# Where the rows of a stacked attention operand stand: three apart, or side by side

## The chip, the cores and the metric

The kernel runs on one core of one Trainium2 chip. The metric is device microseconds of one execution. A core has a matrix engine (TensorE, PE in the rows; its weight loads are PEld), a vector engine (VectorE, DVE), a scalar engine (ScalarE, ACT), GpSimd (POOL) and SyncE (SP), which here does nothing but issue DMAs. The engines run side by side and wait for each other on semaphores. All DMAs of the core share 16 DMA engines. On-chip memory (SBUF) has 128 partitions; a DMA into it names partitions and bytes within them.

## The reference

Four transformer layers over x of 8 sequences of 256 rows of 256 numbers, all in float32, with 16 heads of 16 numbers each. Each layer is conditioned on a vector of each sequence. The layers differ in details: layer 1 is causal, layer 2 has no feed-forward part. Layer 3, cut to what matters:

```
h = layernorm(x, g1, be1) * (1 + scale_msa) + shift_msa
q, k, v = split(h @ Wqkv + bqkv)            # 16 heads of 16
attn = softmax(q @ k.T * scale)             # per head, 256 x 256
x = x + gate_msa * ((attn @ v) @ Wproj + bproj)
h = layernorm(x, g2, be2) * (1 + scale_mlp) + shift_mlp
x = x + gate_mlp * (gelu(h @ W1 + b1) @ W2 + b2)
```

## The kernel before

The work is 32 steps: 4 layers of 8 sequences, one step for each sequence of each layer. Steps overlap by an order written out by hand in one function per engine (`step(g)`). In step g, TensorE does the second half of the scores of g, the values of g, the projection and feed-forward part of the step before (c), the q, k and v products of the step after (a), and the first half of a's scores. So in each step there is a point where TensorE first needs the scores' operands of a (`score(a, 0)`), in order with everything else. In steps 1 to 16 and 25 to 31 the step before has a feed-forward part, and in steps 0 and 17 to 24 it has none; the two kinds of step have different orders.

The scores need more than TensorE's fast float32 form gives, so q and k are each split into a high part and a low part, and the product of one head is q_hi k_hi + q_hi k_lo + q_lo k_hi. The kernel gets these three in one matrix product by stacking them along the contraction: 3 parts x 2 heads x 16 numbers = 96 rows. `q_stack` holds for each head its own 3 x 16 rows with zeros in the other head's rows; `k_stack` holds for each pair of heads all 96 rows. Two more rows (96 and 97, "max rows") of q_stack carry the running maximum for the transposed scores, which contract 98 rows.

The parts are computed by ScalarE (q_hi, k_hi) and VectorE (q_lo, k_lo) in another arrangement, so they pass through DRAM: SyncE writes four tiles of 256 KB each to `qk_dram` (`spill`, line 327), and reads them back into the stacks (`stack`, lines 333 to 344): six transfers of 128 KB into q_stack (three parts times even and odd heads, 16 partitions each) and three of 256 KB into k_stack (32 partitions each). Every run of bytes in them is 1 KB. In the kernel before, part `quad` of contraction row r stands on partition 3 r + quad: a q transfer writes 16 partitions that are three apart (a reach of 46 partitions), a k transfer 32 that are three apart (a reach of 94).

SyncE's queue in a step is, in this order: the four spills, the nine stack transfers of a, the load of `par_sb` (512 KB, read by 128 partitions, line 360), then in steps with a feed-forward part before them the max rows of g's second half and of a's first half (`max_rows`, line 278, transfers of 8 KB). In the other steps ScalarE issues the max rows. TensorE waits for the nine stack transfers at `score(a, 0)` (line 1160; the product is line 1174) and for the max rows at `score_t(g, 4)` (line 1196; the product is line 1202), which stands behind `score(a, 0)` and four products of the feed-forward part in one kind of step, and just ahead of `score(a, 0)` in the other. The first stack is also waited for in the prologue: by TensorE before its first scores, and by SyncE itself before the second stack (line 401).

Of the kernel before, what the change touches and what calls it, by code (L numbers as in the profile page):

```python
# [11 lines left out]
HD = D // H  # L12
# [13 lines left out]
KB = 3 * 2 * HD  # L26
# [75 lines left out]
def cond_seq_blocks(nc, x, cond_t, vecs, rows, ada, weights, out):  # L102
# [7 lines left out]
    with ExitStack() as ctx:  # L110
        def sb(name, shape, dt=F32):
            return ctx.enter_context(nc.sbuf_tensor(name, shape, dt))
# [4 lines left out]
        def sem(name):  # L117
            return ctx.enter_context(nc.semaphore(name))
# [26 lines left out]
        q_stack = [sb(f"q_stack{i}", [P, H, N]) for i in range(2)]  # L145
        k_stack = [sb(f"k_stack{i}", [P, PAIRS, N]) for i in range(2)]
# [58 lines left out]
        q_spill, k_spill, stack_ld = sem("q_spill"), sem("k_spill"), sem("stack_ld")  # L205
# [27 lines left out]
        def wait(eng, s, value):  # L233

            if not isinstance(value, int) or value > 0:
                eng.wait_ge(s, value)
# [54 lines left out]
        def _(sp):  # L291
# [37 lines left out]
            def rows_of(a, part):  # L329

                return qk_dram[a.par, part].rearrange("t (j r) n -> r (t j) n", j=4)

            def stack(a):
                wait(sp, q_spill, a.count(32, 32))
                for quad, part in enumerate((0, 0, 1)):
                    for e in range(2):

                        r0 = 3 * e * HD + quad
                        src = rows_of(a, part)[e * HD:(e + 1) * HD]
                        dst = q_stack[a.par][r0:r0 + 3 * HD - 2:3].rearrange("r (p e) n -> r p e n", e=2)[:, :, e, :]  # L340
                        sp.dma_start(dst, src).then_inc(stack_ld, 16)
                wait(sp, k_spill, a.count(32, 32))
                for quad, part in enumerate((2, 3, 2)):
                    sp.dma_start(k_stack[a.par][quad:quad + KB - 2:3], rows_of(a, part)).then_inc(stack_ld, 16)

            def step(g):
                a, c, done = g.ahead(1), g.back(1), g.back(2)
                mlp = c.exists and HAS_MLP[c.layer]
                if inputs_of(a):
                    spill(a)  # L350
                    stack(a)
                if g.reg is None:
                    wait(sp, x2_done, done.count(1, 1))

                sp.wait_ge(par_st, 16 * (g.layer + 1))
                src = par_dram[g.layer].rearrange("b r d -> b (r d)")[bass.ds(g.seq, 1) if g.reg is not None else slice(g.seq, g.seq + 1)]
                sp.dma_start(par_sb[g.par][:].rearrange("p r d -> p (r d)"),  # L360
                             src.rearrange("b n -> (b n)").partition_broadcast(P)).then_inc(par_ld, 16)
                if done.exists and done.layer == LAYERS - 1:
                    store(done)
                if mlp:
                    max_rows(sp, g, 1)
                if a.exists and HAS_MLP[g.layer]:
                    max_rows(sp, a, 0)
# [28 lines left out]
            sp.wait_ge(q_filled, 2)  # L396
            sp.wait_ge(kv_filled, 4)
            stack(Step(0))
            store_rows(0)
            spill(Step(1))  # L400
            sp.wait_ge(stack_ld, 144)
            stack(Step(1))
            sp.wait_ge(max_ld, 32)
            next_modulation(1)
# [1053 lines left out]
```

## Time and profile before

| | us |
|---|---|
| median of three runs | 1228.14 |
| lowest and highest | 1225.58, 1232.09 |
| the profiled execution's own time | 1228.14 |
| its span, first to last instruction | 1226.3 |
| TensorE busy in the span | 1133.3 (92%) |
| VectorE, ScalarE, GpSimd busy | 794.1, 553.9, 180.2 |
| mean granted TensorE clock | 0.973 of full |

The 1.8 us between span and time lie outside what the profile sees. The busy share of TensorE is an average over stages with different limits, and its weight loads overlap its products. The DMA share in a window is the mean busy share of the 16 DMA engines. "Landing" of a DMA is counted from the start of its issue to its last completion.

### The profile page before, as it was taken

How to read it: one execution, taken by the hardware profiler on the slowest of the kernel's cores; microseconds unless marked ns; L12 is line 12 of the kernel's file. 1: busy time of each engine (PE TensorE's matmuls, PEld its weight loads, DVE VectorE, ACT ScalarE, POOL GpSimd, SP SyncE). 2: the span in 40 equal slices, each digit the busy share in tenths (PEclk: the TensorE clock that was granted, in tenths of full speed). 3: DMA queues.
4: the chain of work that ended last, by engine and by line, in shares of the span. 5: the costliest groups of instructions: out<-in, count | busy, mean ns of one | idle time of the engine just before them, and what ended most of it. 6: DMA issues, size and time to landing. Idle time of an engine off the chain costs nothing.

```text
span 1226.3 us, 22713 instructions
## 1 busy us (share of the span) xinstructions
PE 1133.3 (92%) x7796; PEld 866.3 (71%) x7796; DVE 794.1 (65%) x1861; ACT 553.9 (45%) x1120; POOL 180.2 (15%) x290
## 2 busy tenths in 40 slices
PE   6799999999999999999999988888888999999995
PEld 4567777777787888878787655555555777777765
DVE  6566677766566556655567657777678666766642
ACT  1234555554553344444454424444444455554451
POOL 5010110110112111010110011111112211011010
PEclk9689999999999999999999979999899999999998
DMA  7622333222344233311333313333344233312300
GB/s 263 206 67 85 105 105 105 63 67 78 105 148 158 62 105 105 105 48 57 103 105 109 108 29 113 115 115 113 98 152 128 79 113 113 105 62 69 104 28 17
DMA packets 102706, 123.09 MB, mean 100 GB/s; under 512 B 8992, under 2 KB 96032, under 8 KB 101600
## 3 DMA queue, kind: packets, MB, share of 16 engines
q1 hardware_dynamic: 102048, 121.73, 31.7%
q8 instruction: 48, 0.79, 0.3%
q10 hardware_dynamic: 576, 0.30, 0.1%
q14 instruction: 34, 0.28, 0.1%
HBM read 85.16 MB, written 35.78 MB: 99 GB/s over the span
## 4 chain that ended last, share of the span: by engine, by line
PE 72%; DVE 10%; DMA 7%; issue 4%; ACT 4%; SPq 2%; ACTq 1%; POOL 0%; DVEq 0%; POOLq 0%
PE dense L1149 13%; PE dense L1135 9%; PE s_bank L1174 9%; PE st_bank L1202 8%; PE dense L1080 8%; PE o_bank L1224 7%; DMA q_stack<-max_t 5%; DVE neg_max L780 4%; PE o_bank L1109 3%; PE o_bank L1059 2%; PE o_bank L1095 2%; PE o_bank L1231 2%; PE s_bank L1186 2%; PE s_bank L1178 1%; DVE xn L759 1%
## 5 line engine op out<-in xcount | busy, mean ns | idle before, releaser
L780 DVE TENSOR_REDUCE neg_max<-s_bank 128x2 f32<-128x512 f32 (+1 forms) x512 | 325.8, 651 | 110.0 <-PE s_bank L1174 61.1
L599 ACT ACTIVATE probs<-st_bank 128x512 f32<-128x512 f32 (+1 forms) x512 | 263.8, 568 | 279.1 <-PE st_bank L1202 206.2
L1174 PE MATMUL s_bank<-k_stack,q_stack 96*128 96x256 f32 (+1 forms) x1024 | 248.8, 328 | 7.8 <-DVE neg_max L780 2.2
L1202 PE MATMUL st_bank<-q_stack,k_stack 98*128 98x512 f32 (+1 forms) x512 | 204.6, 468 | 15.6 <-DMA q_stack<-max_t 14.6
L1174 PEld LDWEIGHTS s_bank<-k_stack,q_stack 96*128 96x128 f32 x1024 | 176.4, 197 | 58.4 <-issue 24.6
L1149 PE MATMUL dense<-w_sb,hid 128*128 128x256 f32 x768 | 202.9, 383 | 0.0
L437 POOL TENSOR_TENSOR veps<-mv,eps_c 128x2 f32<-128x2 f32 x65 | 12.7, 195 | 1009.7 <-DVE mv L753 987.7
L1224 PE MATMUL o_bank<-probs,v_aug 128*32 128x256 f32 (+1 forms) x2048 | 133.2, 378 | 19.9 <-ACT v_aug L539 15.6
L1149 PEld LDWEIGHTS dense<-w_sb,hid 128*128 128x128 f32 x768 | 131.1, 191 | 10.5 <-issue 0.4
L1080 PE MATMUL dense<-ht,w_sb 128*128 128x256 f32 x512 | 128.1, 390 | 4.7 <-DVE row_out L739 3.5
L1202 PEld LDWEIGHTS st_bank<-q_stack,k_stack 98*128 98x128 f32 x512 | 93.0, 195 | 52.4 <-DMA q_stack<-max_t 19.5
L587 ACT ACTIVATE hid<-dense,vec 128x256 f32<-128x256 f32 x192 | 80.4, 470 | 100.7 <-PE dense L1135 100.7
L1135 PE MATMUL dense<-ht,w_hi 128*128 128x256 f32 x384 | 116.1, 302 | 4.4 <-DVE ht_lo L870 4.1
L845 DVE COPY o_sb<-o_bank 128x256 f32<-128x256 f32 x128 | 53.4, 417 | 93.0 <-PE o_bank L1224 91.0
L1224 PEld LDWEIGHTS o_bank<-probs,v_aug 128*32 128x32 f32 x2048 | 55.3, 110 | 78.0 <-issue 28.4
L1080 PEld LDWEIGHTS dense<-ht,w_sb 128*128 128x128 f32 x512 | 96.5, 196 | 18.7 <-issue 3.6
L1135 PE MATMUL dense<-ht_lo,w_hi 128*128 128x256 f32 x384 | 109.2, 284 | 0.0
L1135 PE MATMUL dense<-ht,w_lo 128*128 128x256 f32 x384 | 109.2, 284 | 0.0
L1135 PEld LDWEIGHTS dense<-ht,w_hi 128*128 128x128 f32 x384 | 74.1, 193 | 14.1 <-DVE ht_lo L870 12.4
L1135 PEld LDWEIGHTS dense<-ht_lo,w_hi 128*128 128x128 f32 x384 | 74.1, 193 | 0.0
L1135 PEld LDWEIGHTS dense<-ht,w_lo 128*128 128x128 f32 x384 | 73.9, 192 | 0.0
L1095 PE MATMUL o_bank<-w_sb,ht 128*128 128x256 f32 x256 | 65.9, 381 | 0.0
(114 smaller groups left out, 1402.4 us busy)
## 6 DMA issues: line engine op xcount, KB each, us to landing
q_stack<-qk_dram SPq DMA_DIRECT2D x192, 128.0 KB, 2.9
k_stack<-qk_dram SPq DMA_DIRECT2D x96, 256.0 KB, 4.1
par_sb<-par_dram SPq DMA_DIRECT2D x32, 512.0 KB, 5.7
qk_dram<-q_hi SPq DMA_DIRECT2D x32, 256.0 KB, 2.2
qk_dram<-q_lo SPq DMA_DIRECT2D x32, 256.0 KB, 2.2
qk_dram<-k_hi SPq DMA_DIRECT2D x32, 256.0 KB, 2.2
qk_dram<-k_lo SPq DMA_DIRECT2D x32, 256.0 KB, 2.1
w_sb<-w SPq DMA_DIRECT2D x3, 1280.0 KB, 9.5
```

The costliest lines, as they stand in the source:

```text
L587: ins = nc.scalar.activation(hid[:, 2 * i + k], src[:, k], ACT.Gelu, bias=col(l, "b1", 2 * i + k))
L599: nc.scalar.activation(probs[p % 4][:, kt, :, q0:N], src, ACT.Exp, scale=SCORE_SCALE[l]).then_inc(p_sb, 1)
L780: nc.vector.tensor_reduce(neg_max[:, qt, 2 * p:2 * p + 2], split3(bank[:])[:, :, 0:k1], AX.X, ALU.max, negate=True).then_inc(s_max, 1)
L845: nc.vector.tensor_copy(o_sb[q % 2][:], o_bank[q % 2][:, 0:N]).then_inc(o_copy, 1)
L1080: ins = mm(dense[bank][:, t * N:(t + 1) * N], w_qkv(a.layer, kt, c0, c0 + P), ht1[:, kt], start=kt == 0, stop=kt == KT - 1)
L1095: ins = mm(o_bank[1][:, t * D:(t + 1) * D], ht1[:, kt, t * P:(t + 1) * P], w_qkv(a.layer, kt, 2 * D, 3 * D), start=kt == 0, stop=kt == KT - 1)
L1109: ins = mm(o_bank[0][:, t * D:(t + 1) * D], ao_t[:, kt, t * P:(t + 1) * P], w_o(c.layer, kt), start=kt == 0, stop=kt == KT - 1)
L1135: ins = mm(dense[(i + 1) % 2][:, k * N:(k + 1) * N], w, h.bitcast(F32R), start=n == 0, stop=n == len(terms) - 1)
L1149: ins = mm(dense[1][:, t * D:(t + 1) * D], hid[:, j, t * P:(t + 1) * P], w_2(c.layer, j), start=j == 0, stop=j == FT - 1)
L1174: ins = mm(bank[:, e * N:e * N + k1], q_stack[g.par][0:KB, 2 * p + e, qt * P:(qt + 1) * P].bitcast(F32R), k_stack[g.par][0:KB, p, 0:k1].bi ...
L1202: ins = mm(bank[:, :, q0:N], k_stack[g.par][0:KM, p, kt * P:(kt + 1) * P].bitcast(F32R), q_stack[g.par][0:KM, 2 * p:2 * p + 2, q0:N].bitca ...
L1224: ins = mm(o_bank[q % 2][32 * j:32 * j + 32, q0:N], v_aug[g.par][:, kt, 4 * q + j, :], pr[:, kt, j % 2, q0:N], start=kt == 0, stop=kt == T ...
```

## The change

The rows of each part now stand side by side: part `quad` fills partitions 32 quad to 32 quad + 31, the even head in the first 16 and the odd head in the next 16. The q transfers therefore write 16 adjacent partitions each and the k transfers 32 adjacent ones. Rows of q and k are moved alike, so the contraction sums the same 96 products in another order. Number, order, sizes and run lengths of all DMAs are the same, and so are the instructions of all engines; only the destination partitions differ.

```
                 for quad, part in enumerate((0, 0, 1)):
                     for e in range(2):
-
-                        r0 = 3 * e * HD + quad
+                        r0 = quad * 2 * HD + e * HD
                         src = rows_of(a, part)[e * HD:(e + 1) * HD]
-                        dst = q_stack[a.par][r0:r0 + 3 * HD - 2:3].rearrange("r (p e) n -> r p e n", e=2)[:, :, e, :]
+                        dst = q_stack[a.par][r0:r0 + HD].rearrange("r (p e) n -> r p e n", e=2)[:, :, e, :]
                         sp.dma_start(dst, src).then_inc(stack_ld, 16)
                 wait(sp, k_spill, a.count(32, 32))
                 for quad, part in enumerate((2, 3, 2)):
-                    sp.dma_start(k_stack[a.par][quad:quad + KB - 2:3], rows_of(a, part)).then_inc(stack_ld, 16)
+                    r0 = quad * 2 * HD
+                    sp.dma_start(k_stack[a.par][r0:r0 + 2 * HD], rows_of(a, part)).then_inc(stack_ld, 16)
```

## Rows read from the trace of the kernel before

**Rows 1.** The page: the chain that ended last, by engine.

```profile
PE 72%; DVE 10%; DMA 7%; issue 4%; ACT 4%; SPq 2%; ACTq 1%; POOL 0%; DVEq 0%; POOLq 0%
```

**Rows 2.** The page: DMA issues, KB of each, median us to landing.

```profile
q_stack<-qk_dram SPq DMA_DIRECT2D x192, 128.0 KB, 2.9
k_stack<-qk_dram SPq DMA_DIRECT2D x96, 256.0 KB, 4.1
...
w_sb<-w SPq DMA_DIRECT2D x1, 256.0 KB, 3.0
```

**Rows 3.** SyncE's queue in step 14, in order of time: start us, us.

```profile
587.18 3.85 SPq L341 DMA_DIRECT2D q_stack<-qk_dram  x6
591.07 1.90 SPq L344 DMA_DIRECT2D k_stack<-qk_dram  x3
593.20 0.42 SPq L360 DMA_DIRECT2D par_sb<-par_dram  x1
597.17 1.42 SPq L278 DMA_DIRECT2D q_stack<-max_t  x2
```

**Rows 4.** Same stretch by windows: us, engines' busy time, PEclk, DMA share, GB/s.

```profile
588.50:593.00 4.50, 4.35 (x44) 3.50 (x42) 2.22 (x6) 3.75 (x7) 0.00 (x0) 1.00 0.67 200
593.00:595.00 2.00, 2.00 (x19) 1.80 (x17) 1.24 (x5) 0.47 (x2) 0.00 (x0) 1.00 0.99 296
595.00:597.00 2.00, 2.00 (x19) 1.91 (x18) 1.23 (x4) 0.99 (x4) 0.00 (x0) 1.00 0.83 225
```

**Rows 5.** TensorE in the same step, in order of time: start us, us.

```profile
599.31 0.22 PE L1174 MATMUL s_bank<-k_stack,q_stack 96*128 96x128 f32 x1
...
600.37 0.58 PE L1202 MATMUL st_bank<-q_stack,k_stack 98*128 98x512 f32 x1
```

**Rows 6.** Windows: from that point to the next step's stack transfers.

```profile
599.30:626.20 26.90, 26.90 (x201) 20.69 (x200) 16.07 (x41) 11.56 (x26) 4.62 (x8) 1.00 0.08 27
```

**Rows 7.** Tile k_stack: TensorE's idle time before its readers (us, times); DMA landings.

```profile
  DMA q_stack<-max_t: 34.1, 29
...
  DMA k_stack<-qk_dram: 3.9, 8
...
DMA to landing us min/median/max: 3.3/4.1/6.2
```

**Rows 8.** The chain from 660 to 935 us: start us, us, what.

```profile
703.72 6.37 DMA q_stack<-max_t
...
743.98 5.25 DMA q_stack<-max_t
...
774.05 5.76 DMA k_stack<-qk_dram
...
803.58 4.77 DMA q_stack<-max_t
...
923.92 4.95 DMA q_stack<-max_t
```

**Rows 9.** The chain of the whole span: the first max rows, with little else moving.

```profile
48.57 1.90 DMA q_stack<-max_t
```

**Rows 10.** TensorE's weight loads in step 18: start us, us, idle before.

```profile
749.27 0.30 PEld L1202 LDWEIGHTS st_bank<-q_stack,k_stack 98*128 98x128 f32 x2 [1.76 <-DMA q_stack<-max_t]
...
749.96 0.54 PEld L1174 LDWEIGHTS s_bank<-k_stack,q_stack 96*128 96x128 f32 x4
```

**Rows 11.** Windows around the longest of those waits (columns as in rows 4).

```profile
700.00:712.00 12.00, 7.94 (x58) 5.13 (x57) 6.11 (x17) 3.64 (x7) 2.12 (x3) 0.88 0.57 166
712.00:725.00 13.00, 12.69 (x93) 9.73 (x93) 8.93 (x27) 3.37 (x7) 2.37 (x4) 0.76 0.00 1
```

## The prediction, made before the changed kernel ran

> **What bounds the kernel now.** I read the chain first: TensorE carries 72% of it and DMA 7% [rows 1], so TensorE's order of work sets the time, and DMAs come in where TensorE stands still for one. Then the DMA issues, because the change touches nothing else: a q transfer (128 KB) lands 2.9 us after its issue, a k transfer (256 KB) after 4.1, and a transfer of 256 KB into all 128 partitions after 3.0 [rows 2]. The reader should see that the k transfers, which reach only 32 partitions, take longer than the one that reaches all.
>
> Then one step in SyncE's queue and in windows. SyncE issues six q transfers in 3.85 us and three k transfers in 1.90 us, 0.64 us apiece [rows 3]. While the q transfers run, the DMA engines are 0.67 busy at 200 GB/s; 131,072 bytes each 0.64 us is 205 GB/s, so SyncE's issue sets the pace and the DMA engines have a third in hand. While the k transfers run, the demand would be twice that; the engines are 0.99 busy and move 296 GB/s, so there the transfers set the pace. Right behind, beside the load of par_sb, it is 225 GB/s [rows 4].
>
> Then what waits for them. The third k transfer of this step is issued at about 591.07 + 2 x 0.63 = 592.3. A chain piece that begins at such an issue is 5.76 us long [rows 8], so it lands near 598, and TensorE reaches its first reader at 599.31 [rows 5]: a cover of about 1.3 us. The second max-row transfer begins at about 597.9; one that has the DMA engines to itself takes 1.90 us [rows 9], so it lands at 599.8, and its reader starts at 600.37 [rows 5]: a cover of 0.6 us. These max rows stand behind the stack transfers and par_sb in SyncE's queue [rows 3], so they inherit a delay. After that point TensorE is busy 26.90 of 26.90 us [rows 6]: nothing later in the step can absorb a stall.
>
> Over the whole kernel, TensorE waited 8 times of 32 for a k transfer (3.9 us in all) and 29 times of 64 for max rows (34.1 us) [rows 7]. So the cover lies between nothing and about 2 us. For a step with a feed-forward part I take 0.7 us, between the 0.6 and 1.3 of the step above and the quarter of the steps that have none.
>
> In steps 17 to 24 the cover is gone already: the chain holds a piece of 4.8 to 6.4 us of max rows in seven of them and a k piece of 5.76 us in the eighth [rows 8], where the same max rows need 1.90 us when little else moves [rows 9]. They wait for the stack transfers and par_sb to drain. In step 18 TensorE sat idle 1.76 us ahead of L1202, and the scores' first product followed at 749.96 [rows 10].
>
> **The change part by part.** No instruction is added, removed or moved on any engine; the DMAs keep their number, bytes and runs of 1 KB. The matrix products contract the same 96 or 98 partitions with as many columns. I cost all of that at nothing. What changes is where a transfer writes: q into 16 adjacent partitions instead of 16 spread over 46, k into 32 adjacent instead of 32 spread over 94. The trace has no transfer of this size into so few adjacent partitions, so the price is bounded.
>
> Call D the extra time until the last stack transfer lands. Lower end: 0, the writes drain as before. Nothing in the trace says that adjacency should make them quicker, but I keep a gain as a rival. Upper end: the rates fall in proportion to the reach. q at 200 x 16/46 = 70 GB/s makes its 0.786 MB take 11.3 us instead of 3.9, and k at 296 x 32/94 = 101 GB/s 7.8 instead of 2.7, D = 12.5 us. The rows speak against that end: after taking off the 1.90 us of a small transfer [rows 9], a q transfer drains in 1.0 us (131 GB/s) and a k transfer of twice the reach in 2.2 us (119 GB/s) [rows 2]; the wider reach buys no rate. The nearer rows are those of the windows. For q I take 160 GB/s, a fifth less than 200: 4.9 us, +1.0. For k I take the 225 GB/s of the next window, which this queue falls to when its writes get in each other's way [rows 4]: 3.5 us, +0.8. D = 1.8 us.
>
> By the Trainium skill ("SBUF — State Buffer", Door 1: The DMA port swizzle) four adjacent partitions share one port, a transfer's bandwidth goes by the ports it reaches, and partitions 0 to 15 gave 104 GB/s and 0 to 31 gave 189 at 1 MiB. By those figures q would take 7.6 us and k 4.2, D = 5.2 us (an estimate from that page); the rows of this trace cannot show it, since no transfer here is laid out so.
>
> What D costs:
> - 22 steps with a feed-forward part before them that load a stack (1 to 16, 25 to 30): D less the cover, 1.8 - 0.7 = 1.1 us each, 24.2 us. The stack itself and the max rows behind it run out of cover by about the same; the two are not added, as the second wait is spent while TensorE stands at the first.
> - 8 steps without (17 to 24): the max rows land with the rest of the queue, which has no cover, 1.8 - 0.1 = 1.7 us each, 13.6 us.
> - The prologue: TensorE waits for stack 0, 1.1 us. Stack 1 is issued after it, but its first reader comes only after all of step 0, so I count nothing for it.
>
> The load of par_sb also ends later by D, but its readers are an addition on GpSimd, idle 85% of the span by the table, and the gates of a projection in the next step; nothing. The max rows of a's first half are issued at the end of a step, when the DMA share is 0.08 [rows 6]; nothing.
>
> Sum: 24.2 + 13.6 + 1.1 = 38.9 us. The profiled execution took 1228.1, which is also the median, so 1267 us. In general the cost is 31 D - 16.9 us once D is over 0.7. With D between 1.1 and 2.6 the forecast's own range is 1245 to 1292.
>
> Not in the sum is the clock. Around the longest wait, 6.37 us [rows 8], the granted clock averaged 0.88 of full and 0.76 in the 13 us after it, while TensorE was 12.69 us busy [rows 11]: part of it at 1.2 instead of 2.4 GHz, at most 0.24 x 13 = 3.1 us lost. With D = 1.8 the other waits of rows 8 come near that length. Seven such losses would be 22 us; that is part of why the range is wider upwards.
>
> **The rivals.**
> A, the narrow destination is a hard limit: q drains at half the present rate, 100 GB/s (+3.9 us), and k at two thirds, 200 (+1.3), D = 5.2 us, cost 31 x 5.2 - 16.9 = 144, time 1372 us. For it: k transfers into few partitions land later than one into 128 [rows 2]. Against it: the k rate of 296 GB/s is reached with 32 partitions [rows 4]. It decides from D = 2.6 on (over 1292 us). The rule of the Trainium skill quoted above is this rival, with its own figures at 1372 us too.
> B, the writes are absorbed: the third that the DMA engines have in hand in the q stretch [rows 4] and the alternation between the two halves' partitions hide it, so D stays under 1.1. At D = 0.4 only the waits without cover grow, the 8 of steps 17 to 24 and about 8 others, 16 x 0.4 = 6 us: 1234 us; 1228 to 1245 in all. For it: the same bytes through the same engines. Against it: the k stretch, 0.99 busy, has nothing in hand.
> C, faster: adjacent partitions drain quicker, because the spread rows make transfers collide with the 128-partition load behind them. Its place is the eight long pieces of steps 17 to 24 and the waits of rows 7, 38 us together, which is all that can be won. If D is -0.7 the eight steps win 0.7 each and the waits elsewhere about 2 us: 1220 us. It decides from a gain of 6 us (D about -0.6). Against it: nothing in the rows shows such a collision.
> That the change leaves the destinations' cost untouched is B at D = 0.
>
> **How the numbers follow.** Forecast 0.50, A 0.22, B 0.22, C 0.06. What a measurement can tell from no change here is 0.5%, 6 us: under 1222 faster, over 1234 slower. Slower holds the forecast, A and a good third of B (0.09): 0.81. The same: 0.13 of B. Faster: C, 0.06. The range runs from 1231, which leaves out C and the lowest of B, to 1330, which leaves out about half of A: together 2 in 10.
>
> **What would show it.** In the issues of the changed kernel, q should land after about 3.5 us instead of 2.9 and k after about 5 instead of 4.1; the same window of the q stretch should show fewer GB/s at the same or a higher DMA share. TensorE's waits for k transfers should grow from 8 to most of 31, those for max rows from 34 us to some 50; the pieces of 5 us in rows 8 should become 6.5. TensorE's busy time and its products' durations should stay. If the landings don't move, the step on D is wrong; if they move by D and the time by less than 31 D - 16.9, the cover is; if the granted clock falls below its 0.97, the term that I left out was real.

## The result

| | before | changed |
|---|---|---|
| median, us | 1226.86 | 1287.97 |
| lowest and highest | 1221.33, 1232.09 | 1284.08, 1290.83 |
| span of the profiled execution | 1226.3 | 1290.4 |
| mean granted TensorE clock | 0.973 | 0.946 |

The ratio is 1.0495, with a 95% interval of 1.0452 to 1.0541: slower by 61 us. The forecast was 1267 us, the range 1231 to 1330, slower with a chance of 0.81. The profiled execution of the changed kernel took 1292.24 us, a little more than the four compared, so the spans differ by 64.1 us and the medians by 61.

**The profile after.** On the page of the changed kernel the chain and the DMA issues answer to [rows 1, 2].

```profile
PE 66%; DMA 14%; DVE 9%; issue 4%; ACT 3%; SPq 2%; ACTq 1%; POOL 0%; DVEq 0%; POOLq 0%
...
q_stack<-qk_dram SPq DMA_DIRECT2D x192, 128.0 KB, 4.5
k_stack<-qk_dram SPq DMA_DIRECT2D x96, 256.0 KB, 7.1
par_sb<-par_dram SPq DMA_DIRECT2D x32, 512.0 KB, 8.6
```

DMA's share of the chain doubled, from 7% to 14%. The q transfers land 1.6 us later than before, the k transfers 3.0 us.

Step 14 in SyncE's queue (start us, us) answers to [rows 3]:

```profile
608.98 2.82 SPq L340 DMA_DIRECT2D q_stack<-qk_dram  x6
611.85 1.42 SPq L344 DMA_DIRECT2D k_stack<-qk_dram  x3
613.48 0.36 SPq L360 DMA_DIRECT2D par_sb<-par_dram  x1
618.98 1.34 SPq L278 DMA_DIRECT2D q_stack<-max_t  x2
```

Here is something the forecast did not have: the same nine issues take 4.24 us instead of 5.75. Each transfer is now issued earlier and waits longer, so the landing counted from its issue overstates the loss. Counted from the first q issue, and averaged over the 32 stacks from the trace's completion records, the six q transfers land at 2.9, 3.5, 4.2, 4.8, 5.6, 6.2 us before and at 3.3, 4.3, 5.3, 6.3, 7.3, 8.1 us after; the three k transfers at 7.6, 8.7, 10.3 before and 9.3, 10.5, 11.7 after. The q transfers come 1.0 us apart, at a pace that is no longer SyncE's. The last k is late by 1.4 us, not by 3.

The windows of the same step (columns as in [rows 4]: us, busy times of PE, PEld, DVE, ACT, POOL, granted clock, DMA share, GB/s), counted from the first q issue as there:

```profile
610.30:614.80 4.50, 4.35 (x44) 3.50 (x42) 2.22 (x6) 3.76 (x7) 0.00 (x0) 1.00 1.09 151
614.80:616.80 2.00, 2.00 (x18) 1.80 (x17) 1.24 (x5) 0.46 (x2) 0.00 (x0) 1.00 1.12 129
```

The first window moved 200 GB/s at a share of 0.67; now it is 151 GB/s at 1.09. A share over 1 means that records of packets overlap: the share counts the time for which packets are open. I read more share for fewer bytes as transfers that wait for their destination, not as engines that work more; the trace does not show where a packet is held up.

The waits of TensorE for this tile answer to [rows 7] (us, times):

```profile
  DMA q_stack<-max_t: 82.5, 46
...
  DMA k_stack<-qk_dram: 35.3, 31
...
DMA to landing us min/median/max: 5.7/7.1/9.3
```

These rows, and [rows 7], add up two engines of the profile: a wait of TensorE often stands in them twice, once before the weight load and once before the product. So they are no counts of steps. For products alone the rows are these, for the kernel before and then for the changed one (us, times, longest):

```profile
PE st_bank L1202 <- DMA q_stack<-max_t: 14.6, 13, 2.4
...
PE s_bank L1174 <- DMA k_stack<-qk_dram: 1.3, 3, 0.7
```

```profile
PE st_bank L1202 <- DMA q_stack<-max_t: 40.7, 23, 3.9
...
PE s_bank L1174 <- DMA k_stack<-qk_dram: 15.5, 15, 2.7
```

Products waited 3 times for a k transfer and then 15 times, 14.2 us more; for max rows they waited 26.1 us more. And the long pieces of the chain in steps 17 to 24, which answer to [rows 8]:

```profile
727.95 7.08 DMA q_stack<-max_t
...
771.72 7.50 DMA q_stack<-max_t
...
973.16 7.72 DMA q_stack<-max_t
```

The pieces of max rows there, 4.6 to 6.4 us long before, became 7.1 to 7.8. What the clock does around the first of them answers to [rows 11]:

```profile
727.95:735.10 7.15, 2.61 (x36) 1.15 (x35) 3.88 (x11) 0.59 (x2) 2.13 (x3) 0.90 0.93 193
735.10:760.00 24.90, 23.29 (x117) 15.42 (x118) 13.77 (x39) 6.20 (x12) 2.29 (x4) 0.62 0.01 1
```

TensorE was busy for 2.61 of 7.15 us, and in the 24.9 us that follow, with TensorE 23.29 us busy, the granted clock averaged 0.62 of full: most of them at 1.2 GHz.

**Where the 64 us of span went.** The step boundaries are TensorE's first score product of each sequence. I cut the spans there, and show the cut of steps 17 to 24 for the kernel before and then for the changed one:

```profile
674.70:929.60 254.90, 214.87 (x1386) 147.28 (x1387) 182.65 (x438) 102.52 (x205) 35.81 (x56) 0.96 0.35 109
```

```profile
698.30:982.20 283.90, 227.53 (x1386) 158.78 (x1387) 181.12 (x438) 102.16 (x203) 35.66 (x56) 0.88 0.45 98
```

- Steps 17 to 24: 254.9 us became 283.9, +29.0. The clock fell from 0.96 to 0.88, TensorE's busy time rose by 12.7 us for the same products, and its idle time by 16.3.
- The 22 steps with a feed-forward part that load a stack: 40.6 to 41.7 us for the first, 570.8 to 589.3 for the next 15, 218.0 to 228.9 for the last six, +30.5. For the 15 and the six, before and then after:

```profile
103.90:674.70 570.80, 563.10 (x4129) 446.90 (x4129) 362.61 (x866) 275.92 (x570) 77.34 (x128) 1.00 0.30 93
929.60:1147.60 218.00, 209.14 (x1457) 163.34 (x1456) 153.05 (x352) 115.55 (x230) 35.67 (x56) 1.00 0.32 98
```

```profile
109.00:698.30 589.30, 569.49 (x4128) 449.58 (x4128) 358.68 (x866) 276.99 (x569) 76.88 (x128) 0.99 0.41 90
982.20:1211.10 228.90, 215.60 (x1456) 168.20 (x1454) 152.45 (x352) 115.91 (x232) 35.63 (x56) 0.97 0.42 93
```

  TensorE's busy time rose by 0.1, 6.4 and 6.5 us for the same products, 13.0 in all, and its idle time by 17.5.
- To the first score product +0.3, step 0 +3.7, the end +0.6.

These sum to 64.1 us, the difference of the spans. Over the whole span TensorE was busy for 1133.3 us before and 1160.6 after: 27.3 us of the 64.1 are products that took longer, at a lower granted clock, and 36.8 us are idle time. Step 0 at close hand, before and then after:

```profile
39.70:63.30 23.60, 17.61 (x85) 10.86 (x83) 13.78 (x28) 5.17 (x10) 0.00 (x0) 0.64 0.58 185
```

```profile
40.00:67.30 27.30, 19.92 (x83) 12.42 (x83) 13.28 (x26) 4.77 (x9) 0.00 (x0) 0.51 0.65 158
```

### The profile page after: what moved, and what is told of

Its sections match the earlier page's. It is cut to its first block, busy times and chain, and to the rows that moved or that the text cites. A ratio compares the mean times of both kernels' runs of the same rounds, so it can differ in the third digit from the quotient of the medians.

```text
span 1290.4 us, 22713 instructions
## 1 busy us (share of the span) xinstructions
PE 1160.6 (90%) x7796; PEld 887.1 (69%) x7796; DVE 787.2 (61%) x1861; ACT 555.8 (43%) x1120; POOL 179.8 (14%) x290
## 4 chain that ended last, share of the span: by engine, by line
PE 66%; DMA 14%; DVE 9%; issue 4%; ACT 3%; SPq 2%; ACTq 1%; POOL 0%; DVEq 0%; POOLq 0%
PE dense L1149 12%; DMA q_stack<-max_t 10%; PE s_bank L1174 9%; PE st_bank L1202 9%; PE o_bank L1224 7%; PE dense L1080 7%; PE dense L1135 6%; DMA k_stack<-qk_dram 3%; DVE neg_max L780 3%; PE o_bank L1109 3%; PE o_bank L1059 2%; PE o_bank L1231 2%; PE o_bank L1095 2%; PE s_bank L1186 2%; DVE xn L759 1%
## 5 line engine op out<-in xcount | busy, mean ns | idle before, releaser
L1174 PE MATMUL s_bank<-k_stack,q_stack 96*128 96x256 f32 (+1 forms) x1024 | 257.0, 340 | 22.0 <-DMA k_stack<-qk_dram 15.5
L1202 PE MATMUL st_bank<-q_stack,k_stack 98*128 98x512 f32 (+1 forms) x512 | 212.0, 488 | 41.7 <-DMA q_stack<-max_t 40.7
L1174 PEld LDWEIGHTS s_bank<-k_stack,q_stack 96*128 96x128 f32 x1024 | 185.3, 207 | 75.7 <-issue 25.6
L1149 PE MATMUL dense<-w_sb,hid 128*128 128x256 f32 x768 | 207.5, 390 | 0.0
L1224 PE MATMUL o_bank<-probs,v_aug 128*32 128x256 f32 (+1 forms) x2048 | 137.5, 388 | 19.3 <-ACT v_aug L539 16.5
L1202 PEld LDWEIGHTS st_bank<-q_stack,k_stack 98*128 98x128 f32 x512 | 98.3, 209 | 78.3 <-DMA q_stack<-max_t 41.8
L1149 PEld LDWEIGHTS dense<-w_sb,hid 128*128 128x128 f32 x768 | 134.1, 195 | 11.4 <-issue 0.4
L1135 PEld LDWEIGHTS dense<-ht,w_hi 128*128 128x128 f32 x384 | 74.3, 193 | 13.6 <-DVE ht_lo L870 12.4
L852 DVE RECIPROCAL rec<-o_bank 128x8 f32<-128x8 f32 x128 | 26.2, 205 | 70.5 <-PE o_bank L1231 70.0
```

Of the source, the lines that this page charges most:

```text
L852: nc.vector.reciprocal(rec[:], o4[:, :, :, HD]).then_inc(rec_sb, 1)
L1135: ins = mm(dense[(i + 1) % 2][:, k * N:(k + 1) * N], w, h.bitcast(F32R), start=n == 0, stop=n == len(terms) - 1)
L1149: ins = mm(dense[1][:, t * D:(t + 1) * D], hid[:, j, t * P:(t + 1) * P], w_2(c.layer, j), start=j == 0, stop=j == FT - 1)
L1174: ins = mm(bank[:, e * N:e * N + k1], q_stack[g.par][0:KB, 2 * p + e, qt * P:(qt + 1) * P].bitcast(F32R), k_stack[g.par][0:KB, p, 0:k1].bi ...
L1202: ins = mm(bank[:, :, q0:N], k_stack[g.par][0:KM, p, kt * P:(kt + 1) * P].bitcast(F32R), q_stack[g.par][0:KM, 2 * p:2 * p + 2, q0:N].bitca ...
L1224: ins = mm(o_bank[q % 2][32 * j:32 * j + 32, q0:N], v_aug[g.par][:, kt, 4 * q + j, :], pr[:, kt, j % 2, q0:N], start=kt == 0, stop=kt == T ...
```

## The experiments

Theory 1: partitions are reached through doors (the ports of the Trainium skill as the prediction tells them) into SBUF, each of which serves a group of partitions, and a transfer drains at the rate of the doors that it reaches. So the six q transfers, with 16 adjacent rows each, carry the loss; what is queued behind them is late, and the clock adds to it. In three of the kernels below the rows of q and k no longer match, so they compute other scores; all the work is still done. Its rivals: the k transfers carry it; the rate goes by the reach in partitions; the clock costs nothing.

**Only q adjacent.** The k line is that of the kernel before:

```
-                    r0 = quad * 2 * HD
-                    sp.dma_start(k_stack[a.par][r0:r0 + 2 * HD], rows_of(a, part)).then_inc(stack_ld, 16)
+                    sp.dma_start(k_stack[a.par][quad:quad + KB - 2:3], rows_of(a, part)).then_inc(stack_ld, 16)
```

> The q transfers write 16 adjacent partitions as in the changed kernel, the k transfers stay three apart as in the kernel before (q and k rows no longer match, so the scores are of other products; all work is done). In the changed kernel the landings of the six q transfers come 1.0 us apart instead of about 0.6, and k lands late mostly because it starts late. Theory 1 (a transfer drains at the rate of the partitions' doors that it reaches, and q with 16 adjacent rows reaches fewest): most of the 61 us is here, 1265 to 1285 us, q landing at 4.5 us median. Theory 2 (the k transfers, of twice the bytes and already the limit at 0.99 DMA share, carry the loss): 1230 to 1245 us.

Measured: 1270.31 us, ratio 1.0365 (1.0321 to 1.0408). On its page:

```profile
q_stack<-qk_dram SPq DMA_DIRECT2D x192, 128.0 KB, 4.5
k_stack<-qk_dram SPq DMA_DIRECT2D x96, 256.0 KB, 6.5
```

**Only k adjacent.** The q lines are those of the kernel before:

```
-                        r0 = quad * 2 * HD + e * HD
+                        r0 = 3 * e * HD + quad
...
-                        dst = q_stack[a.par][r0:r0 + HD].rearrange("r (p e) n -> r p e n", e=2)[:, :, e, :]
+                        dst = q_stack[a.par][r0:r0 + 3 * HD - 2:3].rearrange("r (p e) n -> r p e n", e=2)[:, :, e, :]
```

> The mirror image: q three apart as before, k in 32 adjacent partitions (rows don't match either; all work is done). Theory 1: q lands in 2.9 us again, k in 4.1 to 5, 1230 to 1245 us. Theory 2: k lands in 6 us or more, 1260 to 1285 us. If both halves cost about 30 us the loss is shared and neither theory alone holds.

Measured: 1238.31 us, ratio 1.0097 (1.0068 to 1.0126). On its page:

```profile
q_stack<-qk_dram SPq DMA_DIRECT2D x192, 128.0 KB, 2.9
k_stack<-qk_dram SPq DMA_DIRECT2D x96, 256.0 KB, 4.4
```

So q carries 3.7% and k 1.0% of the 4.9%. With q adjacent, the k transfers land late although nothing about them changed (6.5 us against 4.1): they wait in the queue. And that 32 adjacent rows cost so little speaks against a rival that I did not test by itself, that a step of one partition slows a transfer whatever its rows reach.

**q two apart, k adjacent.** The two heads of a q part alternate row by row within the same 32 partitions:

```
-                        r0 = quad * 2 * HD + e * HD
+                        r0 = quad * 2 * HD + e
...
-                        dst = q_stack[a.par][r0:r0 + HD].rearrange("r (p e) n -> r p e n", e=2)[:, :, e, :]
+                        dst = q_stack[a.par][r0:r0 + 2 * HD - 1:2].rearrange("r (p e) n -> r p e n", e=2)[:, :, e, :]
```

> As the changed kernel, but the two heads of a q part alternate row by row within the same 32 partitions: each q transfer writes 16 partitions two apart, a reach of 31 instead of 16 (k adjacent; q and k rows don't match; all work is done). Theory 1 (groups of four adjacent partitions share a door, so 16 rows two apart reach as many doors as three apart did): q lands in 2.9 to 3.2 us and the time is that of the kernel with only k adjacent, within 10 us. Rival (the rate goes by the reach in partitions, 31 against 46 before and 16 after): q lands about half way, 3.7 us, and the time stays 20 us or more over the kernel with only k adjacent. The duration of a q issue, 0.60 us before and 0.43 after, will also show if it goes by the step of one or by back-pressure.

Measured: 1239.16 us, ratio 1.0128 (1.0063 to 1.0193), the same as with only k adjacent. Its line of q issues (ns min/median/max, first and last start):

```profile
L340 SPq DMA_DIRECT2D q_stack<-qk_dram x192: 562/600/1477, 28.7 to 1148.1; - x192
```

The q transfers land after 2.9 us, as with rows three apart, although they reach 31 partitions instead of 46. The rate does not go by the reach. What counts here is how closely the rows stand. This agrees with the Trainium skill ("SBUF — State Buffer", Door 1: The DMA port swizzle), by which four adjacent partitions share a port: 16 rows two apart reach eight ports, 16 rows three apart eight or twelve, and 16 adjacent rows four. No kernel here tells groups of four from groups of another size.

**Fewer idle moments for the clock.** The changed kernel with extra products where TensorE waits for the max rows in steps 17 to 24, 30 in each; their results are overwritten:

```
                     if p == PAIRS // 2:
+                        if filler:
+                            wait(pe, p_sb, g.count(16, 2 * p - 1))
+                            for _ in range(filler):
+                                mm(split3(st_bank[0][:])[:, 0], k_stack[g.par][0:KB, p, 0:P].bitcast(F32R),
+                                   q_stack[g.par][0:KB, 2 * p, :].bitcast(F32R), start=True, stop=True)
                         wait(pe, max_ld, g.count(64, 64))
```

> The changed kernel with 30 extra matrix products (128 x 256, 3.2 us at full clock) in each of steps 17 to 24, put where TensorE stands idle for the max rows; their results are overwritten. The wait is 3.3 to 4.3 us long, so they should fit in it. In the changed kernel the mean granted clock of steps 17 to 24 is 0.88 against 0.96 before, and TensorE's busy time there rose by 12 us. Theory 1 (about 10 us of the 61 are the clock): granted clock there back over 0.95, time 1276 to 1282 us. Rival (the clock costs nothing, since TensorE waits in those steps anyway): 1286 to 1295 us. Slower than 1295 us if the extra products don't fit in the wait.

Measured: 1275.60 us, ratio 1.0379 (1.0333 to 1.0426) where the changed kernel had 1.0495. Its window of steps 17 to 24:

```profile
698.00:970.10 272.10, 240.29 (x1625) 174.47 (x1626) 183.23 (x438) 101.66 (x203) 36.03 (x56) 0.98 0.47 103
```

The 240 extra products themselves (busy time of TensorE in the same window):

```profile
698.00:970.10 272.10, 30.84 (x240) 0.98 0.47 103
```

With 240 products more, the stretch is 11.8 us shorter and the clock is 0.98 of full. The other products took 240.29 - 30.84 = 209.45 us, 18.1 less than in the changed kernel and 5.4 less than in the kernel before. TensorE's idle time fell by 24.6 us only, so the extra products outran the waits by 6.2 us. So the clock, which fell to 1.2 GHz after the long waits, does cost time in this stretch. How the 29.0 us divide is better read from the windows above: 12.7 us of longer products and 16.3 us of idle time, 2.0 a step.

**par_sb first, in the changed kernel.** Its load goes ahead of the spills at the head of SyncE's step:

```
+                if g.reg is not None or done.off >= 0:
+                    wait(sp, x2_done, done.count(1, 1))
+                sp.wait_ge(par_st, 16 * (g.layer + 1))
...
+                sp.dma_start(par_sb[g.par][:].rearrange("p r d -> p (r d)"),
+                             src.rearrange("b n -> (b n)").partition_broadcast(P)).then_inc(par_ld, 16)
                 if inputs_of(a):
                     spill(a)
                     stack(a)
```

> The changed kernel with the load of par_sb (512 KB) issued at the head of SyncE's step, ahead of the spills, instead of between the stack transfers and the max rows. Theory 1 (the max rows are late because they drain behind the stacks and par_sb together): par_sb's share of about 2 us leaves the eight waits of steps 17 to 24 (chain pieces of 7.1 to 7.8 us become 5 to 6), and the k transfers lose the company at their end: 1250 to 1270 us. Rival (the max rows wait for the stacks alone, or what is won there is lost at the first reader of the stacks): 1280 to 1292 us.

Measured: 1263.15 us, ratio 1.0235 (1.0188 to 1.0282), inside the forecast of theory 1. Two of the chain's pieces in steps 17 to 24, and one of those in the later steps:

```profile
792.61 6.19 DMA q_stack<-max_t
...
857.51 5.93 DMA q_stack<-max_t
...
1101.79 8.01 DMA k_stack<-qk_dram
```

The max rows' pieces shrink from about 7.4 us to 5.5 to 6.3 (one grew to 8.9), and in the steps with a feed-forward part the chain goes through the k transfers instead: with par_sb gone, the stacks themselves are what is late.

**par_sb first, in the kernel before.** The same edit.

> The same move of the par_sb load in the kernel before. Theory 1: the pieces of 4.8 to 6.4 us of max rows in steps 17 to 24 become 3 to 4.5, the zero-cover waits for k vanish: 1205 to 1218 us. Rival (the queue drains no earlier for the max rows, or par_sb now meets the max rows of the first half): 1224 to 1235 us.

Measured: 1217.31 us, ratio 0.9875 (0.9833 to 0.9917): 14 us faster than the kernel before in the same comparison (1231.58), and 71 us less than the changed kernel. The waits of its products:

```profile
PE st_bank L1202 <- DMA q_stack<-max_t: 3.7, 3, 2.4
...
PE s_bank L1174 <- DMA k_stack<-qk_dram: 0.9, 1, 0.9
```

14.6 us of waits for max rows became 3.7, and 1.3 us for k became 0.9, which bears out a gain of about 11 us. The 14 are not firm: in the other three comparisons the kernel before took 1225 to 1227 us, which would make it 8 to 10. The layout costs 1263.15 - 1217.31 = 46 us where par_sb is out of the way, and 61 where it stands between the stacks and the max rows: some 15 us of the loss came through that neighbour. The 61 alone has 5 us of spread either way, so the 15 is rough.

**The rows on partitions 16 to 111.** In the kernel before:

```
-KB = 3 * 2 * HD
+BASE = 16
+KB = BASE + 3 * 2 * HD
...
-                        r0 = 3 * e * HD + quad
+                        r0 = BASE + 3 * e * HD + quad
...
-                    sp.dma_start(k_stack[a.par][quad:quad + KB - 2:3], rows_of(a, part)).then_inc(stack_ld, 16)
+                    sp.dma_start(k_stack[a.par][BASE + quad:quad + KB - 2:3], rows_of(a, part)).then_inc(stack_ld, 16)
```

> The kernel before with its 96 rows, still three apart, on partitions 16 to 111 instead of 0 to 95 (16 rows of zeros in front, contraction over 112 and 114 rows). If doors are as the Trainium skill's SBUF page has them (by bits 2 to 4 and 6 of the partition), rows 0 to 95 put two thirds of the bytes on half the doors and rows 16 to 111 put the same on each. Theory 1 (the k stretch at 296 GB/s is held by the fuller doors): k lands 0.3 to 0.8 us sooner, 1215 to 1224 us. Rival (three apart, the DMA engines and not the doors set the rate): 1225 to 1230 us, landings as before. A loss would come only if 112 rows make a product or weight load longer than 96.

Measured: 1223.53 us, ratio 0.9925 (0.9892 to 0.9957). But the landings were no better:

```profile
q_stack<-qk_dram SPq DMA_DIRECT2D x192, 128.0 KB, 3.1
k_stack<-qk_dram SPq DMA_DIRECT2D x96, 256.0 KB, 4.1
```

A gain without a mechanism deserved a second look:

> The kernel before on partitions 16 to 111, again with more rounds: the first time its median was 0.75% lower while its landings and its profiled span did not move. If that was a gain the ratio is 0.990 to 0.995 again; if it was the chip's spread, 0.997 to 1.003.

Measured: 1224.79 us, ratio 0.9995 (0.9975 to 1.0014) in five rounds. The first ratio was spread. The 16 extra rows of contraction cost nothing that the runs show. Of the doors the two runs say less than I expected. By the map of the Trainium skill ("SBUF — State Buffer", Door 1: The DMA port swizzle) partitions 0 to 95 put 8 rows on each of eight ports and 4 on each of the other eight, and partitions 16 to 111 do so too, with other ports as the full ones. The edit evened out the two halves, but not the ports, and the fullest port has as many rows as before. So whether the doors bind when rows stand three apart stays open.

**Both edits together**, on the kernel before:

> Both edits on the kernel before: par_sb's load ahead of the spills, and the rows on partitions 16 to 111. If both of the two kernels before it gain, the gains should add to within 3 us since one removes company and the other raises the rate; if either shows none, this shows the other's alone. 1198 to 1215 us expected by theory 1, 1224 to 1235 by the rivals.

Measured: 1216.18 us, ratio 0.9860 (0.9816 to 0.9904), the same as par_sb first alone, as it had to be once the other edit was worth nothing.

**Same doors in a row.** The changed kernel with its q transfers in another order:

```
-                for quad, part in enumerate((0, 0, 1)):
-                    for e in range(2):
+                for quad, part, e in ((0, 0, 0), (1, 0, 0), (0, 0, 1), (1, 0, 1), (2, 1, 0), (2, 1, 1)):
```

> The changed kernel with the same six q transfers in another order: those to partitions 0 to 15 and 32 to 47, which by the Trainium skill's SBUF page are behind the same doors, follow each other, then 16 to 31 and 48 to 63, then 64 to 79 and 80 to 95. In the changed kernel two neighbours in the queue always write behind different doors. Theory 1 (a door's rate is the limit, and a transfer overlaps with its neighbour only where that one has other doors): the pairs can't overlap, q transfers drain 1.1 to 1.3 us apart instead of 1.0, the last k lands 0.3 to 1 us later, 1292 to 1305 us. Rival (the limit goes with the 16 adjacent rows of the transfer itself, whatever its neighbour): 1284 to 1292 us, as the changed kernel.

Measured: 1308.63 us, ratio 1.0678 (1.0642 to 1.0714), 4 us over the expected stretch and clearly over 1.0495. On its page:

```profile
q_stack<-qk_dram SPq DMA_DIRECT2D x192, 128.0 KB, 5.0
k_stack<-qk_dram SPq DMA_DIRECT2D x96, 256.0 KB, 7.6
```

From the completion records, the q transfers land at 3.5, 4.6, 5.7, 6.8, 7.8, 8.6 us, so about 1.1 us apart in the first four instead of 1.0, and the last k at 12.1 instead of 11.7. Same bytes, same rows, same issues; only the neighbours differ. This is hard to explain by anything about a single transfer, and follows if neighbours overlap where they have other doors. But it is not shown: the first pair and the second pair of the new order also read the same rows of `qk_dram` twice in a row (part 0 goes into the stack twice), which the old order does not do. And the effect on the pace is below 0.1 us, less than I expected. The last k is 0.4 us later, 13 us over 32 stacks, and the time is 20 us more. TensorE's busy time is the same (1161.3 us against 1160.6), so the difference is idle time: its products wait 49.6 us for max rows instead of 40.7, and 20.6 for k instead of 15.5.

## Why the prediction was right, and where it was not

The direction, the mechanism and the size class held: time is lost because the stacks land later, TensorE runs out of cover, and nothing later in a step absorbs it. Term by term:

- **The chain of argument from the profile** (cover of a fraction of a microsecond in the feed-forward steps, none in steps 17 to 24, TensorE full after the wait) held, but its evidence was misread. The 8 waits for k and 29 for max rows of [rows 7] count weight loads and products separately, so they say nothing of 8 steps of 32, and the forecast that waits for k go to most of 31 missed: products waited 15 times. The 31 of the tile's row is the sum of 16 weight loads and 15 products.
- **q at 160 GB/s instead of 200**: measured 151 in the same window. By the landings, 0.66 us apart before and 0.97 after, it went from 198 to 135, a third less where I had taken a fifth.
- **D = 1.8 us**: 1.4 us measured for the last k. The q part was worse than forecast (the sixth lands 2.0 us later, not 1.0). The k part made up for it: from the last q landing to the last k landing it was 4.1 us before and 3.6 after, where I had added 0.8. Behind this lies a step that failed: I costed all instructions at nothing, but a transfer to adjacent rows is issued faster, and the k transfers are issued 1.0 us earlier after the first q transfer. That this is what shortened the k part is likely and not shown. The issue lines of the changed kernel and of the kernel before (ns min/median/max):

```profile
L340 SPq DMA_DIRECT2D q_stack<-qk_dram x192: 320/431/1488, 28.7 to 1201.8; - x192
```

```profile
L341 SPq DMA_DIRECT2D q_stack<-qk_dram x192: 561/600/1576, 28.7 to 1139.9; - x192
```

  By the rows alone the k transfers also kept more of their rate: 1.2 us apart for 262 kB, some 220 GB/s, close to the 225 that I took, but the last of them before had stood 1.7 us behind its neighbour, so it had less to lose.
- **22 steps at 1.1 us, 24.2 us**: measured 30.5, 1.4 a step. Of these, 17.5 us are idle time, 0.8 a step, which fits D = 1.4 less a cover of 0.6: the 0.7 that I took for the cover was right on average. The other 13.0 us are products that took longer, at a clock of 0.99 instead of 1.00 in 15 of the steps and 0.97 instead of 1.00 in six. I had put that at nothing, since I looked for a clock loss in steps 17 to 24 alone.
- **8 steps at 1.7 us, 13.6 us**: measured 29.0. The landings cost 16.3 us of idle time (2.0 a step; I had set the max rows' delay equal to that of the stacks, but their pieces grew by 2.1 us, from 5.3 to 7.4 on average). The other 12.7 us were the clock, which I had named, priced at up to 22 us and left out of the sum.
- **The prologue at 1.1 us and step 0 at nothing**: measured 0.3 and 3.7. The step "stack 1 costs nothing, its reader comes late" missed that the first max rows come while stack 1 still lands. The 1.90 us of [rows 9] were not quite "with little else moving" either: by the completion records the last k transfer of stack 1 landed 0.5 us before the max rows in the kernel before, and 0.4 us before them in the changed one, 2.5 us later. The piece became this:

```profile
49.41 3.45 DMA q_stack<-max_t
```

  Of the 3.7 us, 1.4 are idle time and 2.3 the clock, 0.64 before and 0.51 after in the windows above.
- **The load of par_sb counted at nothing**: its readers did not mind, but its company did cost the max rows, some 15 us of the 61 by the two kernels with the load moved. These are not on top of the terms above, but a part of them.

So 39 us forecast against 61. The sum priced idle time alone, and idle time grew by 36.8 us of the 64.1 of span; the step that failed is the clock at nothing in the sum, which measured 27.3. That 38.9 comes so near 36.8 is in part luck: the 22 steps came out 6.7 us below their term, steps 17 to 24 2.7 above and step 0 1.4, and D was 1.4 and not 1.8. Of the rivals, A (a hard limit, 1372 us) fell: the q rate fell by a quarter to a third and not by half, though the kernels that move only q, or set q two apart, show that its mechanism, a narrow destination that drains slower, is at work. The Trainium skill ("SBUF — State Buffer", Door 1: The DMA port swizzle) has 104 GB/s for partitions 0 to 15, for one transfer of 1 MiB; this queue of 128 KB transfers kept 135, and D was 1.4 us where the estimate from that page was 5.2. B fell with the landings, C with the sign.

Also misread was [rows 7] in rival C: the 38 us that could be won at most count weight loads and products both; the products waited 15.9 us.

What stays open: whether the clock in the feed-forward steps fell for the same reason as in steps 17 to 24, where alone extra products were tried; how many adjacent partitions share a door; whether queued neighbours with other doors overlap; and whether the doors bind at all when rows stand three apart.

## What to carry to other kernels

A narrow DMA (16 to 32 partitions) into SBUF should spread its rows: for 16 rows two apart was as good as three, and adjacent rows cost a quarter to a third of the rate; for 32 rows adjacent ones cost 1.0% of this kernel's time. Look for what stands behind a slowed transfer in the same queue, and move what isn't urgent, as par_sb here, out of the stretch in which an urgent small transfer must land: that alone made this kernel about 1% faster. Price the clock along with the idle time: here 36.8 us more of idle time came with 27.3 us of longer products. And when a profile lists weight loads and products as two engines, do not add their waits.

## What the runs showed of the hardware that I had not expected

- The duration of a DMA's issue on SyncE goes by the step of the destination's partitions: 0.43 us for q and 0.45 for k with adjacent rows, 0.60 and 0.61 with rows two or three apart, with the same number of 1 KB runs, and whatever the other transfers did. In the kernel with only q adjacent, k still took 0.61:

```profile
L343 SPq DMA_DIRECT2D k_stack<-qk_dram x96: 561/610/1525, 31.5 to 1171.8; - x96
```

- The DMA share rises when less is moved: 0.67 at 200 GB/s became 1.09 at 151. The share is the time for which packets are open, and where it passes 1 it cannot be work of the engines alone.
- A small transfer issued by another engine is not spared: the max rows that ScalarE issues (8 KB) took 1.90 us at a DMA share of 0.29 in step 0, about 5 us behind the stacks in steps 17 to 24 of the kernel before, and over 7 there in the changed one.
